# Narrow attentions: the maximum in spare contraction rows, three buffers of turned queries and keys, and a tile's order of work laid out anew

### What is the reference?

```
# heads of 16: 32 query heads, 8 key heads; a batch has 128 tokens
q = (layernorm(x) @ Wq); k = ctx @ Wk; v = ctx @ Wv      # block 0 also turns q and k by their position
scores = einsum('bhqd,bhkd->bhqk', q, repeat(k, 4)) / 4
probs  = softmax(scores)
x = x + (einsum('bhqk,bhkd->bhqd', probs, repeat(v, 4)).reshape(b, s, 512) @ Wo)
```

### What does the change do?

The head dimension is 16, and the high and low halves of a head's queries and keys fill three slots of 32 rows out of the 128 contraction rows. The fourth (rows 96 to 127) was empty. Now the turned maximum, divided by 64, is written into the queries' fourth slot and the keys' fourth slot holds 64, so that the one matmul of the turned scores takes the maximum off too; L811 is gone. For that, `turn_max` is eight transposes of 128 x 128 in f16, four into bank S0 and the same four into bank Q. DVE spreads two of the four heads out of S0, ACT the other two out of Q (`spread_max` on both engines, two instructions each, on 32 partitions). `max_hi` is two instructions.

Queries and keys have three buffers each (b % 3), and SP waits for the turned scores of tile b - 3. The engines' loops are laid out anew: where the steps were conditions on g, tables now give them. The scores of a tile's last two units are one in unit 5 and one in unit 6; `proj_kv` is 3 matmuls in unit 5 and 9 in unit 6; `out_proj` is 3 in unit 6, and 9 in unit 7 behind `turn_max`; `out_T` is in unit 2 instead of 3. DVE's `add`, `normalise` of the second half and the rope products come one unit earlier, and `normalise`'s first half goes behind the spreading. POOL's `max_lo` goes ahead of the `probs_lo` of unit 6, and `roped_q` is one unit earlier. The pieces of `w_out` go to steps -3, -2, 0 and 1.

The core of the diff; the projections' and output projection's own bodies only take a list of chunks in place of a half, and are left out:

```diff
+SCORES_AT = {2: (0, 1), 3: (2, 3), 4: (4, 5), 5: (6,), 6: (7,)}
+FIRST_SCORES_AT = {2: (0, 1), 3: (2, 3), 4: (4, 5), 5: (6, 7)}
+PROJ_Q_AT = {0: (0, 1), 1: (2, 3)}
+PROJ_KV_AT = {5: (0,), 6: (1, 2, 3)}
+OUT_PROJ_AT = {6: (0,), 7: (1, 2, 3)}
...
-        if at <= j < at + PIECES:
-            return [(k, j - at)]
+    for k, at in zip(items, ((-3, -2, 0, 1), (24, 25, 26, 27)) if n == 0 else ((-3, -2, 0, 1), (24, 25, 26, 27), (58, 59, 60, 61))):
+        if j in at:
+            return [(k, at.index(j))]
...
-        chunk_rows = sb("chunk_rows", [G, P], BF16)
-        max_parts = sb("max_parts", [P], BF16)
...
-        qst_turned = qst[:, :, :].rearrange("p a (r t) -> p a r t", t=S)
-        max_rows = bd_flat[:, 2048:3072].bitcast(BF16).rearrange("p (a b) -> p a b", a=2)
+        q_home = [bd_hi[:, 0, :], bd_hi[:, 1, :], bd_flat[:, 2048:4096]]
+        k_home = [bd_flat[:, 0:1024], bd_flat[:, 1024:2048], kT[:, :, :].rearrange("p a b -> p (a b)")]
+
+        def qst(b):
+
+            return q_home[b % 3]
+
...
-                if b >= 2:
-                    sp.wait_ge(ng_turned, (BB - 1) * G)
+                if b >= 3:
...
                 sp.wait_ge(nb_qparts if n == 0 else nb_qlo, b + 1)
-                sp.dma_start_transpose(qst_turned[:, b % 2], q_parts[:, :]).then_inc(nb_qturned, 16)
+                sp.dma_start_transpose(qst(b).rearrange("p (r t) -> p r t", t=S), q_parts[:, :]).then_inc(nb_qturned, 16)
                 sp.wait_ge(nb_kparts if n == 0 else nb_klo, b + 1)
-                sp.dma_start_transpose(kst_turned[:, b % 2], k_parts[:, :]).then_inc(nb_kturned, 16)
+                sp.dma_start_transpose(k_home[b % 3].rearrange("p (r t) -> p r t", t=S), k_parts[:, :]).then_inc(nb_kturned, 16)
...
                 pool.memset(vn_hi[:, :, :, ND], 1.0)
                 pool.memset(vn_lo[:, :, :, ND], 0.0)
-                pool.memset(k_parts[:, :], 0.0).then_inc(nb_kzero, 1)
+                pool.memset(k_parts[:, :], 0.0).then_inc(k_zero, 1)
+                pool.wait_ge(k_zero, n + 1)
+                for m in range(2):
+                    op = pool.memset(k_part_slots[:, 3, m], MAX_SCALE)
...
-                pool.tensor_tensor(max_slots[:, 1], negmax_n[:, :].rearrange("p (m h) -> p m h", m=2), max_slots[:, 0],
-                                   ALU.subtract).then_inc(nb_max_lo, 1)
+                src = max_scaled[:, :].rearrange("p (m c h) -> p m c h", m=2, c=4)
+                pool.tensor_tensor(max_slots[:, 1], src, max_slots[:, 0], ALU.subtract).then_inc(nb_max_lo, 1)
...
-                    if rope and g == 3 and p < B:
+                    if rope and g == 2 and p < B:
                         roped_q(p)
                     if rope and g == 4 and p < B:
...
-                    if g == 6 and f < B:
+                    if g == 5 and f < B:
                         max_lo(n, f)
                     if rope and g == 6 and p < B:
...
                 def turn_max(b):
                     pe.wait_ge(nb_max_lo, n * B + b + 1)
-                    pe.transpose(bank[S0][:, :].bitcast(BF16)[:, 0:P], max_parts[:, :], ident_b[:, :]).then_inc(nb_maxT, 1)
...
+                    for to in (S0, Q):
+                        for ch in range(4):
+                            mm = pe.transpose(halves16(to)[:, ch * P:(ch + 1) * P], max_parts[:, ch * P:(ch + 1) * P],
+                                              ident_16[:, :])
+                    mm.then_inc(nb_maxT, 1)
 
                 def turned_scores(j):
                     b, g = divmod(j, G)
                     if g == 0:
                         pe.wait_ge(nb_max_rows, n * B + b + 1)
+                        pe.wait_ge(nb_max_rows_act, n * B + b + 1)
                     if j >= 2:
                         pe.wait_ge(ng_exp, n * UNITS + j - 1)
                     m, ch = divmod(g, 4)
-                    to = bank[PT0 + j % 2][:, :]
-                    pe.matmul(to, kst[:, b % 2, ch, m, :], qst[:, b % 2, ch * 512:(ch + 1) * 512], start=True, stop=False)
-                    pe.matmul(to, chunk_rows[:, g, :], max_rows[:, b % 2, :], start=False, stop=True).then_inc(ng_turned, 1)
+                    pe.matmul(bank[PT0 + j % 2][:, :], kst(b)[:, ch, m, :], qst(b)[:, ch * 512:(ch + 1) * 512],
+                              start=True, stop=True).then_inc(ng_turned, 1)
 
                 def attend(j):
...
-                    if 2 <= g <= 5 and f < B:
-                        scores(f, 2 * g - 4)
+                    if f < B:
+                        for e in scores_at(f, g)[:1]:
+                            scores(f, e)
                     if 2 <= j <= UNITS + 1:
                         attend(j - 2)
-                    if g < 2 and p < B:
-                        proj_q(p, g)
-                    if 2 <= g <= 5 and f < B:
-                        scores(f, 2 * g - 3)
-                    if g == (3 if b < B else 2) and b >= 1:
+                    if g in PROJ_Q_AT and p < B:
+                        proj_q(p, PROJ_Q_AT[g])
+                    if f < B:
+                        for e in scores_at(f, g)[1:]:
+                            scores(f, e)
+                    if g == (2 if b < B else 2) and b >= 1:
                         out_T(b - 1)
-                    if g == 5 and p < B:
-                        proj_kv(p)
+                    if g in PROJ_KV_AT and p < B:
+                        proj_kv(p, PROJ_KV_AT[g])
                     if g == 7 and f < B:
                         turn_max(f)
...
-                    if g in (6, 7) and 1 <= b < B:
-                        out_proj(b - 1, g - 6)
+                    if g in OUT_PROJ_AT and 1 <= b < B:
+                        out_proj(b - 1, OUT_PROJ_AT[g])
...
+                    src = negmax_n[:, :].rearrange("p (m c h) -> p m c h", m=2, c=4)
+                    act.activation(max_slots[:, 0], src, ACT.Copy, scale=1 / MAX_SCALE)
+                    act.activation(max_scaled[:, :], negmax_n[:, :], ACT.Copy, scale=1 / MAX_SCALE).then_inc(nb_max_hi, 1)
+
+                def spread_max(b):
+                    act.wait_ge(nb_maxT, n * B + b + 1)
+                    src = halves16(Q)[96:128, 0:512].rearrange("p (c t) -> p c t", c=4)
+                    for h in (2, 3):
+                        op = act.activation(max_rows(b)[:, h], src, ACT.Copy, scale=c("max_head")[96:128, h:h + 1])
+                    op.then_inc(nb_max_rows_act, 1)
 
                 def soft(j):
                     J = n * UNITS + j
...
+                    if g == 7 and f < B:
+                        spread_max(f)
                     if g == 7 and p < B:
...
                 def spread_max(b):
                     BB = n * B + b
                     dve.wait_ge(nb_maxT, BB + 1)
-                    if b >= 2:
-                        dve.wait_ge(ng_turned, (BB - 1) * G)
-                    dve.tensor_tensor(max_rows[:, b % 2, :].rearrange("p (h t) -> p h t", h=HPG),
-                                      bank[S0][:, :].bitcast(BF16)[:, 0:P].unsqueeze(1).broadcast_to([P, HPG, P]),
-                                      c("max_head").unsqueeze(2).broadcast_to([P, HPG, P]), ALU.mult).then_inc(nb_max_rows, 1)
+                    src = halves16(S0)[96:128, 0:512].rearrange("p (c t) -> p c t", c=4)
+                    for h in (0, 1):
+                        op = dve.tensor_scalar(max_rows(b)[:, h], src, c("max_head")[96:128, h:h + 1], None, ALU.mult)
+                    op.then_inc(nb_max_rows, 1)
 
                 def normalise(b, half):
                     BB = n * B + b
...
                     f, p = b + 1, b + 2
-                    if g == 1 and b >= 2:
+                    if g == 0 and b >= 2:
                         add(b - 2)
-                    if g == 2 and b >= 1:
+                    if g == 1 and b >= 1:
                         normalise(b - 1, 1)
...
                         q_part(p)
-                    if 2 <= g <= 5 and f < B:
-                        for e in (2 * g - 4, 2 * g - 3):
+                    if f < B:
+                        for e in scores_at(f, g):
                             row_max(f, e)
-                    if rope and g == 2 and p < B:
...
-                    if g == 7 and f < B:
+                    if g == 6 and f < B:
                         spread_max(f)
-                    if g == 7 and p < B:
+                    if g == 6 and p < B:
                         kv_low(p)
```

More of the change, by code:

```diff
@@ L767, in proj_kv @@
                     mm = passes(bank[KV][:, 0:256], [(ctxT_hi[:, k, tok(b)], ctxT_lo[:, k, tok(b)], wkh[:, k, :],
-                                                      wkl[:, k, :]) for k in range(DC)])
-                    mm.then_inc(nb_proj, 1)
-                    if b == B - 1:
+                                                      wkl[:, k, :]) for k in chunks], start=chunks[0] == 0,
+                                stop=chunks[-1] == 3)
+                    if chunks[-1] == 3:
+                        mm.then_inc(nb_proj, 1)
```

(9 more changed lines are left out.)

77 lines of the change are left out of this document (40 added, 37 removed).

### What does the profiler show before the change?

How to read it: one execution, slowest core, us unless ns; L and a number is a source line. 1 busy time by engine, 2 the same in 40 slices (tenths; PEclk the granted TensorE clock), 3 DMA queues, 4 the chain that set the end, 5 groups by cost and what they waited for, 6 DMA issues and landing times.

```text
span 2159.1 us, 39910 instructions
## 1 busy us (share of the span) xinstructions
PE 1995.0 (92%) x13920; PEld 1147.6 (53%) x13920; DVE 1587.5 (74%) x4091; ACT 1335.2 (62%) x3897; POOL 204.8 (9%) x207
## 2 busy tenths in 40 slices
PE   4887999999999999999976797999999999999778
PEld 2554444466666666666643464444555555555444
DVE  6666555677777777777768576767798889988773
ACT  3665212287777777777753565434788888888621
POOL 3674000000000000000000463000000000000020
PEclk8899999999999999999998998999999999999999
DMA  5231111224444544453530331111044333343200
GB/s 215 62 55 16 59 59 40 78 58 95 108 81 91 110 85 91 81 114 74 95 79 20 74 69 36 59 69 49 16 93 92 71 90 93 62 90 83 62 6 39
DMA packets 318935, 157.65 MB, mean 73 GB/s; under 512 B 309648, under 2 KB 309648, under 8 KB 311312
## 3 DMA queue, kind: packets, MB, share of 16 engines
q1 hardware_dynamic: 318736, 155.09, 31.2%
HBM read 77.44 MB, written 2.10 MB: 37 GB/s over the span
## 4 chain that ended last, share of the span: by engine, by line
PE 59%; DVE 26%; ACT 8%; issue 4%; DMA 1%; POOL 1%; SPq 0%; ACTq 0%; DVEq 0%; POOLq 0%
PE bank L702 54%; ACT hid L1628 4%; DVE hid L2221 3%; DVE masked L2180 3%; DVE negmax L2184 2%; DVE wa_lo L1746 2%; DVE x L2193 2%; DVE oT_lo L2211 2%; DVE negmax_n L1920 1%; DVE wo_lo L1746 1%; ACT bd_hi L1505 1%; PE bank L794 1%; PE bank L810 1%; PE bank L811 1%; DVE xnT_lo L1813 1%
## 5 line engine op out<-in xcount | busy, mean ns | idle before, releaser
L702 PE MATMUL bank<-xnT_hi,wa_hi 128*128 128x512 f16 x736 | 279.1, 379 | 4.2 <-PE bank L702 1.8
L702 PE MATMUL bank<-xnT_hi,wa_lo 128*128 128x512 f16 x736 | 279.1, 379 | 0.0
L702 PE MATMUL bank<-xnT_lo,wa_hi 128*128 128x512 f16 x736 | 279.1, 379 | 0.0
L702 PE MATMUL bank<-wo_hi,oT_hi 128*128 128x512 f16 x576 | 221.5, 385 | 28.2 <-DVE oT_lo L2211 27.2
L2221 DVE SCALAR_TENSOR_TENSOR hid<-probs,inv_total,hid 128x256 f16<-128x256 f32 (+1 forms) x512 | 179.9, 413 | 81.4 <-ACT hid L1628 81.4
L702 PE MATMUL bank<-wo_hi,oT_lo 128*128 128x512 f16 x576 | 221.4, 384 | 0.0
L702 PE MATMUL bank<-wo_lo,oT_hi 128*128 128x512 f16 x576 | 221.2, 384 | 0.0
L702 PE MATMUL bank<-wa_hi,xnT_hi 128*128 128x512 f16 (+3 forms) x640 | 203.1, 323 | 6.7 <-DVE hid L1882 2.6
L702 PE MATMUL bank<-wa_lo,xnT_hi 128*128 128x512 f16 (+3 forms) x640 | 203.0, 323 | 0.0
L702 PE MATMUL bank<-wa_hi,xnT_lo 128*128 128x512 f16 (+3 forms) x640 | 202.9, 323 | 0.0
L1587 ACT ACTIVATE probs<-bank,negmax,rms_r 128x256 f32<-128x256 f32 x256 | 140.9, 560 | 96.3 <-DVE negmax L2177 96.3
(11 more groups left out here) (252 smaller groups left out, 4860.3 us busy)
## 6 DMA issues: line engine op xcount, KB each, us to landing
raw<-in_w_qkv_dram SPq DMA_DIRECT2D x18, 1536.0 KB, 7.0
raw<-in_w_out_dram SPq DMA_DIRECT2D x18, 1024.0 KB, 5.3
raw<-in_w_ffn_dram SPq DMA_DIRECT2D x15, 1024.0 KB, 4.9
pT<-hid SPq DMA_TRANSPOSE x256, 3.1
...
kT<-k SPq DMA_TRANSPOSE x128, 2.4
```

Of the source, the lines that this page charges most:

```text
L702: mm = pe.matmul(dst, l, r, start=start and k == 0, stop=stop and k == n - 1)
```

### What were the times without the change?

| | us |
|---|---|
| runs of before | 2165.17, 2166.19, 2166.44 (median 2166.19) |
| span of the profiled execution, first to last instruction | 2159.1 |
| its own time | not listed; the median lies 7.1 above its span |
| both narrow stages, from the first scores to the last output | some 310 |
| PE, DVE, ACT, POOL busy over the span | 1995.0, 1587.5, 1335.2, 204.8 |
| mean granted TensorE clock | 0.972 |

### What happened to the run time?

The kernel now needs 1.1% less time.

The changed kernel takes 2141.39 us (four runs, 2140.43 to 2142.09) against 2165.68 before (four runs): a ratio of 0.989, interval 0.9878 to 0.9902. The forecast was 2141. The total was right, several of its terms were not, and it is luck that the errors cancelled.

The account below looks back on a forecast made before the run. POOL and ACT were taken to bound stage 0's regular tiles, while PE's net counts in stage 1. Stage 0's -16.2 and stage 1's -8.7 made -24.9 from 2166.2, so 2141 us (chance 0.53), range 2129 to 2156.

Parts of the forecast that it names:

- Regular tiles of stage 0: Stage 0, tiles 2, 4 and 5: 15.2 us each instead of 16.03, together -2.8, with PE not the bound.
- POOL's round: POOL's loop in a regular stage 0 tile: 8.75 falls to 7.43, 7.28 becomes 7.76, together 15.2 us.
- The slack of 0.2: Stage 0's regular tiles: the keys' slack before PE's first scores shrinks from 0.8 to 0.2 us.
- Tile 1 of stage 0: Its four weight pieces, 1.67 each in DVE, leave; it becomes a regular tile, 22.11 to 15.2: -6.9 us.
- The tails: Behind each stage's last tile: of PE's wait for `normalise`, some 2.5 us goes in stage 0, 3.5 in stage 1.
- four pieces in the prologue and the tile on ACT and DVE +1.5: Stage 1, tile 0: the moved weight pieces cost 1.5 us; with L811 -1.7 and entry +1.0, the tile gets +0.8.
- four tiles -4.0: Stage 1, tiles 2 to 5: PE's net counts, -1.24 + 0.25 for the keys in each, -4.0 us in all.
- Tile 6 -0.2: Stage 1, tile 6: gets 0.2 us shorter.
- 0.25 for the keys: Stage 1, where PE is quicker: PE waits 0.25 us for the keys in each tile.
- the rival of late keys: ACT's spreading delays the keys' DMA; PE waits 2.25 us in each of 14 tiles: 2173 us, chance 0.04.
- The clock rival: Thinner PE work lowers PE's clock in every tile, 14 x 2.5 = 35 us: 2176 us, chance 0.04.
- The third buffer: Stage 0, tile 6: SP issues queries earlier, leaving 1.0 of the 2.69 us wait for the keys: -1.7.

Follow-up runs that it names:

- the one edit to `normalise`: Kernel before, with DVE's `normalise` of the second half one step earlier in a stage's last tile, ahead of the layer norm's roots: 2159.02 us, ratio 0.9976.

### Why was the prediction right or wrong?

*Regular tiles of stage 0: right, 14.9 for 15.2, with the account half right.* POOL's round is real in the new order (7.17 and 7.76 for 7.43 and 7.76; putting `max_lo` back costs 0.9) and was taken as the bound of the old one, where moving it alone brings 0.3. L811 alone brings 0.4, both 0.5, and the whole change 1.2: the rest comes only with the new order, and which of its parts brings it wasn't tried. That PE isn't the bound was right; doubling the matmul costs 0.94 of 1.73. The slack of 0.2 that was to be left for the keys wasn't there: PE waits 0.42 to 0.55 for them in each of these tiles.

*Tile 1 of stage 0: right,* -7.2 for -6.9, by a path that was partly another. "in DVE each took 1.67" holds for two of the four pieces (80.99 and 83.78); the others took 1.23 and 1.26, and in the new order four of them there cost 4.1. The entry was taken to be uncovered in tile 0 alone, but tile 1 has no `out_proj` behind its `turn_max` either: from there to the first turned score it is 2.36 now and was 1.02.

*The tails: right,* and shown by the one edit to `normalise`: -2.3 and -2.7 of -2.2 and -3.6.

*Stage 1: wrong, -0.8 for -8.7.* Tiles 0 to 6 were to get 5.2 shorter together and got 2.8 longer here, 0.8 longer in the profile with two buffers; so some 2 of the 8 belong to this execution. Three steps failed.

1. "four pieces in the prologue and the tile on ACT and DVE +1.5": on DVE all four come behind the spreading and so in tile 0, three in a row ahead of row maxima, and tile 0 got 3.0 longer (1.5 with two buffers) where +0.8 was forecast; without them it is 14.0 to 14.6 in three of four runs. The order on DVE wasn't followed, and the row of 0.68 was the shortest of four; the other three of stage 1's tile 1 took 1.23, 1.08 and 1.23 (1220.48, 1226.81, 1229.61). POOL runs two `probs_lo` of 1.18 and 1.16 beside the three (from 1188.98 and 1190.61). In and around the narrow stages of all 14 profiles a piece of this size with no POOL instruction beside it takes 0.67 to 0.69, and so do the 68 that begin ahead of POOL's, the first of these three among them; of the 161 that begin behind one, all but four (0.02 behind) take 0.9 or more. By the rule of the Trainium skill that the prediction named ("SBUF — State Buffer", "SBUF: two separate sides"), the one that starts first shuts the other out for the whole instruction, and the trace agrees. Pieces that do fall into a prologue cost time as well, 3.0 in stage 0 of the run with them there.
2. "four tiles -4.0": the regular ones did -0.9 on average (15.69, 16.17, 15.75 to 14.82, 14.84, 15.15), but tile 3, which holds pieces, +1.3 at a clock of 0.91 for 1.00. Its excess isn't in PE's work, but in pieces between row maxima: with one piece a tile it is gone.
3. "Tile 6 -0.2" and "0.25 for the keys": the rival of late keys happened, at a fifth of its price in the regular tiles (0.45 to 0.48 there in stage 1) and in full in tile 6, where no projections fill PE: a wait of 2.55 where it was 1.64, at a clock of 0.78, +2.0.

*The clock rival, held for improbable, was partly true.* Not in regular tiles: 1.00 there, in all runs. But in tiles 0, 1, 3 and 6 of stage 1 the windows after show 0.80, 0.89, 0.91 and 0.78 (0.89, 1.00, 0.83 and 0.89 with two buffers); before, tiles 1 to 6 of the stage all showed 1.00. Tile 3 has the most profiles. With L811 or its double in it (before, `normalise` alone, `max_lo` early, the matmul doubled) it took 16.6 to 17.1, always at 1.00; in the changed order with its pieces left there 16.5 to 20.1, in five of six profiles at 0.83 to 0.91. So less of PE's work went with a lower clock and a longer tile there. The Trainium skill ("TensorE: Matmul & The Clock Gate", "A second HAM failure mode: psum-queue depth-cycling"), which the prediction set against the trace of before, puts such changes of the clock down to frequent short idles. The trace doesn't bear that out: regular tiles have such idles, 0.42 to 0.55 ahead of the scores, at 1.00, and the falls in tiles 0 to 6 of the changed kernel's profile begin in or behind single waits of 1.4 to 2.6.

*The third buffer: wrong.* The -1.7 in tile 6 was given for queries that come early. Two buffers cost 0.1 there. What is late are the keys, as one rival had it, and they already were before: of the wait of 2.69 the profile names the queries, but these were issued at 161.95 and landed 6.0 later, at 168.0, and the keys, issued at 164.69, 4.1 later, at 168.8, 0.2 ahead of PE's 168.95. So early queries had little to bring, and the sign "no PE wait above 1.1 for DMA in tile 6" failed with 2.39 and 2.55.

*Two slips in the rivals' prices,* without weight for the rest: five times the idle of 0.86 is 4.3, not 4.5, and with regular tiles of 16.0 tile 1 gains 6.1, not 6.9.

*Why the total came out: by luck.* Stage 1 gave 8 less than forecast. Its place was taken by three things that weren't in the sum: 2.4 in the prologue of stage 0 (profiles of the changed kernel and its variants reach the first `turn_max` at 50.3 to 52.3, except the one that puts pieces there, those of the kernel before and its variants at 53.3 to 54.4; which of the start-up steps does it wasn't tried), 1.7 in untouched stretches, and the 3.8 by which the medians differ more than the profiled spans.
